# Rows of 4,096 integers in place of 2,048 in the converting transfers of a multi-hot embedding kernel

### What is the reference?

```python
def _multihot_emb(idx_int, W):
    x = idx_int.astype(jnp.float32)
    emb = jnp.einsum('bv,ev->be', x, W)
    return emb / jnp.sum(x, axis=1, keepdims=True)
rate_emb = emb_rate[rate_idx]
genre_emb = _multihot_emb(genre_idx, W_genre)
director_emb = _multihot_emb(director_idx, W_director)
actors_emb = _multihot_emb(actors_idx, W_actor)
feats = jnp.concatenate((rate_emb, genre_emb, director_emb, actors_emb), axis=1)
return jnp.einsum('bf,ef->be', feats, W_lin) + b_lin
```

### Which lines change?

The stream in HBM is laid out so that all eight chunks of a slab lie behind one another in the row of a partition. One transfer with 128 rows of 4,096 integers (16 KB in HBM, 8 KB in SBUF) fills a slab, on one semaphore, for which TensorE waits at the slab's first chunk and VectorE ahead of its check. The four transfers of the last slab keep their sizes. The second path reads halves of the longer rows.

```diff
--- before.py
+++ after.py
@@ -109,7 +109,7 @@
         product_banks = [r[:, 2 * h:2 * h + 2, :].rearrange("p t (a e) -> p (t a) e", e=E)
                          for r in (acts[1], acts[0], gens, dirs) for h in range(2)]
 
-        landed = [[sem(f"x_landed_{r}_{h}") for h in range(2)] for r in range(RING)]
+        landed = [sem(f"x_landed_{r}") for r in range(RING)]
         last_landed = [sem(f"x_last_landed_{i}") for i in range(len(LAST_PARTS))]
         w_landed = [sem(f"w_landed_{i}") for i in range(2)]
         tail_landed, rate_landed, small_landed = sem("tail_landed"), sem("rate_landed"), sem("small_landed")
@@ -166,7 +166,7 @@
                         slab = sp.snap(q * SLABS + s)
                         for h in range(2):
                             sp.wait_ge(wide_used[h], past(slab))
-                            sp.dma_start(wide_raw[:, h, :], x_stream[bass.ds(slab, 1), h].rearrange("s p n -> (s p) n")
+                            sp.dma_start(wide_raw[:, h, :], x_stream[bass.ds(slab, 1), :, h * HALF * COLS:(h + 1) * HALF * COLS].rearrange("s p n -> (s p) n")
                                          ).then_inc(wide_landed[h], 16)
                     sp.wait_ge(wide_merged, past(3 * q + 3))
                     sp.dma_start(rows(q), out_sb[:, 0, :, :]).then_inc(wide_stored, 16)
@@ -176,9 +176,7 @@
         @block.gpsimd
         def _(pool):
             def load(n):
-                for h in range(2):
-                    nc.gpsimd.dma_start(ring[:, n % RING, h * HALF * COLS:(h + 1) * HALF * COLS], x_stream[n, h]
-                                        ).then_inc(landed[n % RING][h], 16)
+                nc.gpsimd.dma_start(ring[:, n % RING, :], x_stream[n]).then_inc(landed[n % RING], 16)
 
             load(0)
             nc.gpsimd.dma_start(tail_bf[:, :], x_dirtail[:, :]).then_inc(tail_landed, 16)
@@ -198,8 +196,7 @@
                 load(n)
             wait_free(TOTAL - 1)
             for i, (lo, hi) in enumerate(LAST_PARTS):
-                h, at = lo // HALF, lo % HALF
-                nc.gpsimd.dma_start(ring[:, RING - 1, lo * COLS:hi * COLS], x_stream[TOTAL - 1, h, :, at * COLS:(at + hi - lo) * COLS]
+                nc.gpsimd.dma_start(ring[:, RING - 1, lo * COLS:hi * COLS], x_stream[TOTAL - 1, :, lo * COLS:hi * COLS]
                                     ).then_inc(last_landed[i], 16)
 
         @block.scalar
@@ -309,8 +306,7 @@
                 nc.vector.tensor_tensor(out_sb[:, q % 2, :, :], so_far, term[:, :, :], ALU.add).then_inc(merged, 1)
 
             def check(n):
-                for h in range(2):
-                    dve.wait_ge(landed[n % RING][h], 16 * (n // RING) + 16)
+                dve.wait_ge(landed[n % RING], 16 * (n // RING) + 16)
                 if n:
                     dve.wait_ge(checked, n)
                 else:
@@ -422,8 +418,8 @@
                             for i, (lo, hi) in enumerate(LAST_PARTS):
                                 if lo == j:
                                     pe.wait_ge(last_landed[i], 16)
-                        elif j % HALF == 0:
-                            pe.wait_ge(landed[s][j // HALF], 16 * q + 16)
+                        elif j == 0:
+                            pe.wait_ge(landed[s], 16 * q + 16)
                         if q == 0:
                             pe.wait_ge(lo_done, (c + W_STREAM) // GROUP + 1)
                         if c < SHARED:
@@ -512,8 +508,8 @@
     x[full_d:full_d + ACT_TAIL] = a["r_actors_idx"][:, full_a:].T
     x[full_d + GENRE_AT:full_d + GENRE_AT + GENRES] = a["r_genre_idx"].T
     x[full_d + P:] = a["r_actors_idx"][:, 0:full_a].T
-    x = columns(x).reshape(SLABS, 2, HALF, P, NQ, COLS).transpose(4, 0, 1, 3, 2, 5)
-    stream = np.ascontiguousarray(x).reshape(TOTAL, 2, P, HALF * COLS)
+    x = columns(x).reshape(SLABS, SLAB, P, NQ, COLS).transpose(3, 0, 2, 1, 4)
+    stream = np.ascontiguousarray(x).reshape(TOTAL, P, SLAB * COLS)
     w = np.zeros((WSLOTS, E, P), a["L0_rec_W_actor"].dtype)
     w[W_GENRE, :, GENRE_AT:GENRE_AT + GENRES] = a["L0_rec_W_genre"]
     w[W_DIRTAIL, :, 0:DIR_TAIL] = a["L0_rec_W_director"][:, full_d:]
```

### What does the profiler show before the change?

One profiled execution on the slowest core, in us unless ns is written; L12 is line 12 of the kernel. 1 busy time (PEld: TensorE's weight loads), 2 busy tenths in 40 slices (PEclk: granted clock), 3 DMA queues, 4 the chain that ended last, 5 costly groups with the idle time before them and its releaser, 6 DMA issues.

```text
span 218.8 us, 3314 instructions
## 1 busy us (share of the span) xinstructions
PE 143.0 (65%) x1436; PEld 126.3 (58%) x1436; DVE 139.3 (64%) x130; ACT 18.8 (9%) x32; POOL 44.4 (20%) x88
## 2 busy tenths in 40 slices
PE   0859799999666665566666666556665655665560
PEld 0759799999455554455455555445554545554450
DVE  6328999999988458844448458834446447855580
ACT  2328700100000000000000000000000000000090
POOL 7930000331342111122211111112221000000000
PEclk9999999589999999999999999999999999999997
DMA  6999999999999999999999999999999999999910
GB/s 202 376 237 214 214 213 213 213 214 216 213 212 213 225 213 212 214 214 214 212 213 214 222 213 213 214 214 215 212 213 213 216 219 213 212 215 214 206 30 27
DMA packets 12875, 45.74 MB, mean 209 GB/s; under 512 B 1452, under 2 KB 2220, under 8 KB 12726
## 3 DMA queue, kind: packets, MB, share of 16 engines
q0 software_dynamic: 11840, 41.99, 95.9%
q1 hardware_dynamic: 1020, 3.53, 4.4%
HBM read 86.97 MB, written 0.52 MB: 400 GB/s over the span
## 4 chain that ended last, share of the span: by engine, by line
DMA 67%; DVE 21%; issue 3%; ACT 2%; PE 2%; POOL 0%; SPq 0%; DVEq 0%; ACTq 0%; POOLq 0%
DMA ring<-x_stream 62%; DVE seen L318 13%; DMA w<-w_pairs 5%; DVE w_rest L266 2%; DVE w_parts L257 2%; ACT junk L226 2%; PE acts L402 2%; DVE onehot L279 1%; DVE sums L294 1%; PE gens L402 1%; DVE rate_i L281 1%; DVE seen L288 1%; ACT junk L237 1%; DVE rate_i L277 1%; DVE onehot L274 1%
## 5 line engine op out<-in xcount | busy, mean ns | idle before, releaser
L318 DVE TENSOR_TENSOR seen<-seen,ring 128x2048 uint32<-128x2048 uint32 x39 | 89.4, 2292 | 60.4 <-DMA ring<-x_stream 59.3
L381 PE MATMUL acts<-w_parts,ring 128*128 128x193 bf16 x1008 | 95.8, 251 | 44.6 <-DMA ring<-x_stream 44.6
L381 PEld LDWEIGHTS acts<-w_parts,ring 128*128 128x128 bf16 x1008 | 83.8, 99 | 55.9 <-DMA ring<-x_stream 55.5
L180 POOL DMA_DIRECT2D ring<-x_stream x78 | 41.5, 553 | 116.3 <-DVE seen L318 112.4
L381 PE MATMUL dirs<-w_parts,ring 128*128 128x193 bf16 x272 | 25.5, 247 | 13.8 <-DMA ring<-x_stream 13.8
L381 PEld LDWEIGHTS dirs<-w_parts,ring 128*128 128x128 bf16 x272 | 21.9, 97 | 17.4 <-DMA ring<-x_stream 17.2
L226 ACT ACTIVATE junk<-ring,minus_one 128x512 bf16<-128x512 uint16 (+1 forms) x3 | 3.4, 1148 | 166.5 <-DMA ring<-x_stream 166.4
L402 PE MATMUL acts<-small_sb,w 128*128 128x128 f32 x50 | 9.7, 375 | 3.5 <-DMA w<-w_pairs 3.5
L402 PEld LDWEIGHTS acts<-small_sb,w 128*128 128x128 f32 x50 | 9.1, 280 | 4.0 <-DMA w<-w_pairs 3.8
L266 DVE TENSOR_TENSOR w_rest<-acts,w_parts 128x512 f32<-128x512 f32 (+1 forms) x7 | 4.4, 635 | 8.2 <-ACT w_parts L214 7.9
L257 DVE TENSOR_TENSOR w_parts<-w_rest,w_parts 128x512 bf16<-128x512 f32 (+1 forms) x11 | 7.0, 646 | 0.0
(11 more groups left out here) (49 smaller groups left out, 48.4 us busy)
## 6 DMA issues: line engine op xcount, KB each, us to landing
ring<-x_stream POOLq DMA_DIRECT2D x79, 512.0 KB, 44.2
w<-w_pairs SPq DMA_DIRECT2D x1, 2048.0 KB, 11.7
w<-w_pairs SPq DMA_DIRECT2D x1, 576.0 KB, 4.0
out<-out_sb SPq DMA_DIRECT2D x4, 128.0 KB, 6.9
small_sb<-small SPq DMA_DIRECT2D x1, 259.0 KB, 4.2
ring<-x_stream POOLq DMA_DIRECT2D x1, 256.0 KB, 45.8
ring<-x_stream POOLq DMA_DIRECT2D x2, 128.0 KB, 46.0
rate_i<-rate SPq DMA_DIRECT2D x1, 48.0 KB
```

Source lines behind the costliest of these rows:

```text
L180: nc.gpsimd.dma_start(ring[:, n % RING, h * HALF * COLS:(h + 1) * HALF * COLS], x_stream[n, h]).then_inc(landed[n % RING][h], 16)
L318: nc.vector.tensor_tensor(seen[:, :], seen[:, :], ring[:, n % RING, :].bitcast(U32), ALU.bitwise_or).then_inc(checked, 1)
L381: return nc.tensor.matmul(region[:, t, 0:MOVING], entries, w_parts[0:rows, slot, 0:MOVING], start=start and t % 2 == 0, stop=stop, skip_gr ...
```

### How fast was the old version?

| | before |
|---|---|
| time, median of 3 runs | 220.51 us (220.44 to 220.81) |
| the profiled execution | 220.57 us, span 218.8 us |
| TensorE (PE) busy | 143.0 us, 65% of the span |
| VectorE (DVE) busy | 139.3 us, 64% |
| GpSimd (POOL) busy | 44.4 us, 20% |
| software DMA queue | 11840 packets, 41.99 MB, 95.9% of 16 engines |
| HBM read | 86.97 MB |

### What happened to the run time?

Change in run time: -0.68%.

The changed kernel takes 219.01 us (median of 7 runs, 218.48 to 219.94), against 220.50 us for the kernel before beside it: a ratio of 0.9932 (95% interval 0.992 to 0.9945), so 1.5 us or 0.7% faster. The profiled execution took 219.01 us with a span of 217.2 us.

A forecast was written before the change was run, and what follows sets the result against it. The prediction took the integer stream's transfers as the bound: 45 ns saved of 4,900 ns a slab, 1.7 us over roughly 39 slabs, 1.4 us booked, giving 219.1 us, range 217.4 to 220.9 us.

The forecast's parts named there:

- The bound: Integer stream: its transfers limit the kernel, DMA share above 1, TensorE busy 31 us and VectorE 28 to 30 of 50.
- The size of the gain: Stream's DMA engines: 45 ns of 4,900 ns a slab saved, 1.7 us over roughly 39 slabs, of which 1.4 us booked.
- the equal price: DMA engines: estimated 5 ns for each of eight rows and one completion saved per engine and slab.
- the discount: Stream's gain: only 1.4 us booked of the 1.7 us reckoned over roughly 39 slabs.
- the coarser hand-over: TensorE waits for whole slabs, starting up to 2.4 us later; no matter, as the queue holds about 44 us of work.
- the main line: TensorE in the stream: needs 3.05 us of each 4.9 us, so finishes before the next slab lands; 219.1 us.
- the stated danger: TensorE's longer pause lowers its clock: 6.1 us a slab, late releases, dry queue, about 223 us; slower overall 0.18.
- The start-up: Larger rows take engines from the weight transfer (11.7 us); VectorE's first check at 37.1 us moves back some microseconds.
- long rows might be cut into the old pieces: Stream's transfers: if so, only the completions go and the time stays near 220.2 us.

### Why was the prediction right about the time and wrong about its parts?

**The main cause.** The kernel became 1.5 us faster because its sixteen DMA engines, which carry the integer stream without a break and set the end, spend less on overhead. Over seven slabs with no store of the output between them, a slab takes 4.870 us instead of 4.914 us; over 39 slabs the 44 ns are 1.7 us, and the last landing comes 1.6 us earlier. Both parts of the change contribute. With one transfer for a slab and the old rows a slab took 4.896 us and the kernel 219.84 us; with the long rows as well, 4.870 us and 219.01 us. That transfers count by themselves is clearest where rows of 1,024 integers came in one transfer or in four: 222.75 and 224.47 us.

| rows and transfers of a slab, for each engine | kernel, us | slab, us |
|---|---|---|
| 8 rows, 1 transfer (the changed kernel) | 219.01 | 4.870 |
| 16 rows, 1 transfer | 219.84 | 4.896 |
| 16 rows, 2 transfers (before) | 220.42 to 220.50 | 4.914 |
| 32 rows, 1 transfer | 222.75 | 4.957 |
| 32 rows, 4 transfers | 224.47 | 5.011 |

Read down the table, a row costs an engine 3.3 to 3.8 ns (26 ns for eight, 61 ns for sixteen), and a transfer 18 ns (18 ns for one, 54 ns for three). Single starts scatter by some hundredths of a microsecond, so each of these distances is good to about 5 ns a slab. The median of the 24 distances from 85 us to the last whole slab gives 3.8 and 3.4 ns a row, 15 and 17 ns a transfer. The median times agree in size: 2.7 and 4.7 ns a row, 15 ns a transfer both times. The whole gain is firmer than its split: the mean of the same 24 distances, with the stores in it, also falls by 46 ns a slab (119.87 to 118.77 us in all), but there 36 ns of it fall to the transfer and 10 ns to the rows. The Trainium skill states in "DMA: Bandwidth & Descriptors", section "Why small descriptors are slow (HBM only)", that a bus inside the DMA engine adds about 3 cycles for each packet. At the 850 MHz of the page's section "Specifications", and with one row taken as one packet, as the profile counts them, I work that out to an estimate of 3.5 ns. The 3.3 to 3.8 ns of these traces agree with it in size; that the time of a row is spent there, and not in HBM's answer to shorter pieces, no run here shows.

**The bound** was read rightly. The prediction took the transfers as the limit because the DMA share was above 1 and TensorE and VectorE were busy for 31 and 28 to 30 of 50 us. Each kernel that changed only rows or transfers moved in the order of its distance between slabs.

**The size of the gain** was right in its sum and wrong in its parts. The prediction had no row of the trace for the overhead and put 5 ns on every row and every completion, a figure that no run shows: 40 ns for eight rows and 5 ns for one completion, 45 ns a slab. Measured were 26 ns and 18 ns, 44 ns. The step that failed is the equal price; the two errors cancelled, and that was luck. Of the 1.76 us that 45 ns make over 39 slabs (it wrote 1.7) it booked 1.4 us and gave no reason for the discount; measured were 1.5 us. For a change of the transfers alone the same step would have missed: it gives 0.2 us where about 0.6 us was measured (220.42 to 219.84 us).

**That the coarser hand-over would not matter** held. GpSimd's issue of a slab waited for VectorE before, all but once; from 80 us on it now waits for TensorE every time, but it still comes about 44 us before the landing. The waits before, and then those of the changed kernel (waiting line, what it waited for, us in total, times, longest):

```profile
POOL ring L180 <- DVE seen L318: 112.4, 28, 27.2
```

```profile
POOL ring L179 <- PE acts L377: 68.8, 16, 6.0
...
POOL ring L179 <- DVE seen L314: 55.2, 10, 35.1
```

These are waits for a free place in the ring, while nine slabs stand in the queue. They cost nothing as long as the queue isn't empty, and the DMA line of the page shows no gap.

**The clock** is the step where the main line missed and the stated danger was half right. The main line had TensorE at 3.05 us a slab with its clock at 1.00. The single longer pause, about 2.0 us where there had been two of 0.95 us a slab, did bring the clock down, to 0.85 to 0.90. The prediction tied that to slabs released late, a dry queue and 223 us, and this did not follow: at 0.86 TensorE was busy 36.4 of 50 us, 3.5 us for each slab of 4.87 us on average. The 6.1 us that the danger counted with needs half speed throughout, while the clock dropped only for some slabs and not for all of such a slab. Matmuls of the changed kernel (start us, us, engine, line; in brackets the pause before):

```profile
94.81 2.85 PE L377 MATMUL acts<-w_parts,ring 128*128 128x193 bf16 x32 [2.02 <-DMA ring<-x_stream]
99.69 4.47 PE L377 MATMUL acts<-w_parts,ring 128*128 128x193 bf16 x32 [2.04 <-DMA ring<-x_stream]
104.53 2.85 PE L377 MATMUL acts<-w_parts,ring 128*128 128x193 bf16 x32 [0.37 <-DMA ring<-x_stream]
```

The slab at 99.69 us had a mean granted clock of 0.62, between half and full, and took 4.47 us, 1.6 us more than its neighbours at 1.00. TensorE was still through 0.37 us before the next slab landed, which is a small margin, and the next slab ran at 1.00 again. A slab released late would not have emptied the queue at once either, as nine slabs stood in it. With fourteen small extra matmuls in each pause the clock was 0.96 to 0.97 and a slab still took 4.873 us.

**The start-up** went as described. The 2 MB weight transfer landed after 14.1 us in place of 11.7 us, and VectorE's first check moved from 37.1 to 39.6 us. That the longer rows beside it are the reason fits the kernels with one transfer for a slab, where it took 10.3, 13.0 and 14.1 us with rows of 1,024, 2,048 and 4,096 integers; but with the same long rows and the extra matmuls it took 15.5 us, so rows aren't all of it. The delay cost nothing, as the ring held ten slabs and the engines went on filling it.

**That long rows might be cut into the old pieces** did not happen: the queue carries 4,992 rows fewer, and 624 completions. (For that case the prediction named 220.2 us; its own 5 ns for a completion give 220.3 us.)

Left open: the changed kernel's runs spread over 1.5 us, and those with one transfer and old rows over 1.7 us, where the kernel before stays within 0.6 us in all but one of 17 runs. The distance between slabs where nothing is stored doesn't explain this, and around the stores of the output single slabs vary by more than the whole gain of 44 ns. The cause of that spread wasn't tried.

### What carries over to other kernels?

When a stream of transfers saturates the DMA engines, price a change of its shape by each engine's overhead, rows and transfers apart, and multiply by the number of slabs: here 3.3 to 3.8 ns a row and 15 to 18 ns a transfer, against some 4.8 us for a slab's data (an estimate: 4.870 us less eight rows and one transfer), so longer rows and fewer transfers were worth 0.7% and no more. Before fearing a coarser hand-over, compare how far ahead the issues run (44 us here) with the delay that it adds. A clock that fell because TensorE paused was harmless here, as its slower work, 4.5 us, still fitted between two landings 4.87 us apart; check that margin before relying on it.

### What did the hardware show that I had not expected?

Sending the same bytes in one transfer instead of two, with the rows unchanged, takes 18 ns less of a slab (15 ns by the medians), as much as four or five rows; I had priced a completion like a row. And the granted clock answered to a small change: with pauses of about 2.0 us behind each slab that ran at full clock it was 0.85 to 0.90, with pauses of mostly 1.5 to 1.7 us it was 0.96 to 0.97, and with two pauses of 0.95 us a slab, before the change, 1.00. Nor did the slower level last: in the changed kernel a slab with a mean of 0.62 took 4.5 us, and each time the next one ran at 1.00.
